# Relative-position attention with routed experts: the own key tile's far value and the order of the band in the first pass

**Profile.** One profiled execution on the slowest core, in us unless ns is written; L12 is line 12 of the kernel. 1 busy time (PEld: TensorE's weight loads), 2 busy tenths in 40 slices (PEclk: granted clock), 3 DMA queues, 4 the chain that ended last, 5 costly groups with the idle time before them and its releaser, 6 DMA issues. The chain is left out here.

```text
span 2954.5 us, 57935 instructions
## 1 busy us (share of the span) xinstructions
PE 2699.4 (91%) x24582; PEld 1326.1 (45%) x24582; DVE 1784.5 (60%) x2807; ACT 1381.3 (47%) x2572; POOL 633.5 (21%) x1308
## 2 busy tenths in 40 slices
PE   7779999999999999999999999899999659998996
PEld 4334344434434343444445344444433346675665
DVE  5576777777677777767777777777675222322112
ACT  3313555455455645555564555555456312223231
POOL 4330211122132112212221221222122201112112
PEclk9857999999999999999999999999999869999998
DMA  4920100110021002001100100110000221002000
GB/s 121 202 62 5 33 19 2 24 39 2 2 41 22 2 20 39 6 2 37 26 2 16 37 12 2 34 29 2 9 2 1 61 77 47 8 8 72 0 15 15
DMA packets 116758, 85.19 MB, mean 29 GB/s; under 512 B 64462, under 2 KB 111922, under 8 KB 116498
## 3 DMA queue, kind: packets, MB, share of 16 engines
q1 hardware_dynamic: 116498, 81.48, 12.0%
HBM read 54.06 MB, written 26.90 MB: 27 GB/s over the span
## 5 line engine op out<-in xcount | busy, mean ns | idle before, releaser
L814 ACT ACTIVATE pr<-st_ps 128x512 f32<-128x512 f32 x2048 | 1095.4, 597 | 820.3 <-PE st_ps L737 460.3
L888 DVE TENSOR_REDUCE mx<-sc_ps 128x1 f32<-128x1024 f32 x1024 | 1237.6, 1222 | 398.6 <-PE sc_ps L668 231.6
L862 POOL COPY pw<-pr 32x128 f32<-32x128 f32 (+2 forms) x1136 | 455.9, 401 | 1659.2 <-ACT pr L814 1600.3
L737 PE MATMUL st_ps<-qs,ks 105*128 105x512 bf16 (+9 forms) x2560 | 648.2, 345 | 88.5 <-ACT pr L814 60.7
L668 PE MATMUL sc_ps<-ks,qs 105*128 105x512 bf16 (+7 forms) x2304 | 671.7, 359 | 8.9 <-DVE mx L888 5.7
L756 PE MATMUL o_ps<-pr,vs 128*17 128x512 f32 (+9 forms) x5120 | 560.9, 526 | 0.1
L737 PEld LDWEIGHTS st_ps<-qs,ks 102*128 102x128 bf16 (+1 forms) x2560 | 189.9, 99 | 546.5 <-ACT pr L814 340.8
L668 PEld LDWEIGHTS sc_ps<-ks,qs 105*128 105x128 bf16 (+1 forms) x2304 | 219.9, 99 | 227.8 <-DVE mx L888 33.8
L1245 PE MATMUL hp_ps<-x1t,w1s 128*128 128x512 f32 x512 | 234.6, 613 | 20.4 <-ACT hid L1304 13.8
L679 PE MATMUL sc_ps<-ident,bt 128*32 128x96 f32 (+2 forms) x6016 | 246.6, 234 | 0.0
L1256 PE MATMUL op_ps<-w2s,hid 128*128 128x256 f32 x1024 | 223.6, 379 | 0.0
(11 more groups left out here) (159 smaller groups left out, 1345.8 us busy)
## 6 DMA issues: line engine op xcount, KB each, us to landing
qs<-q_parts SPq DMA_DIRECT2D x48, 256.0 KB, 4.1
ks<-k_parts SPq DMA_DIRECT2D x48, 256.0 KB
q_parts<-parts SPq DMA_DIRECT2D x32, 192.0 KB, 3.1
k_parts<-parts SPq DMA_DIRECT2D x32, 192.0 KB, 3.1
v_ones<-vst SPq DMA_DIRECT2D x8, 576.0 KB, 4.1
vs<-v_ones SPq DMA_DIRECT2D x8, 576.0 KB, 4.2
xn<-in_L_attn_hidden_states SPq DMA_DIRECT2D x8, 512.0 KB, 5.5
attended<-on SPq DMA_DIRECT2D x8, 512.0 KB, 3.8
```

Source lines behind the costliest of these rows:

```text
L737: mm = pe.matmul(st[:, u % RING, a - CH * c:e - CH * c], ks[0:rows, buf, h, P * kt:P * kt + P], qs[0:rows, buf, c, h, a - CH * c:e - CH * ...
L814: act.activation(pr[:, s % RING, h, :], st[:, u % RING, :], ACT.Exp).then_inc(s_exp, 1)
L862: pool.tensor_copy(pw[dst:dst + k, :, :, q // EDGE % TPC, q // P], pr[src:src + k, s % RING, :, q - CH * c:q - CH * c + EDGE]).then_inc(s_ ...
L888: dve.tensor_reduce(mx[:, TPC * h + i, half:half + 1], sc[:, j % 2, :], AX.X, ALU.max).then_inc(s_dtk, 1)
```

**Old kernel.**

- Time, median of 3: 2952.63 us (2950.0 to 2953.6)
- Profiled execution: time, span: 2956.17 us, 2954.5 us
- TensorE busy: 2699.4 us (91%)
- VectorE busy: 1784.5 us (60%)
- ScalarE busy: 1381.3 us (47%)
- GpSimd busy: 633.5 us (21%)
- Mean granted clock of TensorE: 0.944 of full speed

**Reference program.**

```python
# x: (2, 2048, 256), 16 heads of 16; rel_k, rel_v: (41, 16)
idx = clip(pos[None, :] - pos[:, None], -20, 20) + 20
attn1 = einsum('bhqd,bhkd->bhqk', q, k)
attn2 = einsum('bhqd,qkd->bhqk', q, rel_k[idx])
attn  = softmax((attn1 + attn2) / 4)
w1 = einsum('bhqk,bhkd->bhqd', attn, v)
w2 = einsum('bhqk,qkd->bhqd', attn, rel_v[idx])
out = (w1 + w2) @ Wo.T + bo
```

**Modification.** In the first pass the own key tile's 128 columns now belong to the right wide product, for all 128 queries, and the two products on 64 rows are gone. The band holds the difference to the right far value there, so its quarters get 64, 96, 128 and 128 columns in place of 64, 96, 96 and 64; the two corners of 32 columns stay. The band follows both banks' wide products of the job. In the second pass the far value changes at the end of the key tile (`place` is P in `scores`) and not at its middle. The line of relative terms becomes a single one, one more block of the band is copied from PSUM, and its last corner is written by VectorE alone, times a triangle `lower` that GpSimd makes once.

```diff
-    eng.tensor_scalar(line[:, 0, 0:far0], line[:, 0, 0:far0], first, last, ALU.add, ALU.subtract)
-    eng.tensor_scalar(line[:, 0, far0:o + MR], rel[:, 0:NREL - 1], last, None, ALU.subtract)
-    eng.tensor_scalar(line[:, 0, LINE - MR:LINE], rel[:, 1:MR + 1], first, None, ALU.subtract)
-    eng.tensor_scalar(line[:, 1, 0:MR - 1], rel[:, MR + 1:NREL - 1], last, None, ALU.subtract)
-    eng.tensor_scalar(line[:, 1, o - MR + 1:o + MR + 1], rel[:, 1:NREL], first, None, ALU.subtract)
-    chain.link(eng, eng.tensor_scalar(line[:, 1, o + MR + 1:LINE], line[:, 1, o + MR + 1:LINE],
-                                      last, first, ALU.add, ALU.subtract))
+    eng.tensor_scalar(line[:, 0:MR], rel[:, MR + 1:NREL], last, None, ALU.subtract)
+    eng.tensor_scalar(line[:, MR:o - MR], line[:, MR:o - MR], first, last, ALU.add, ALU.subtract)
+    eng.tensor_scalar(line[:, o - MR:o + MR + 1], rel[:, :], last, None, ALU.subtract)
+    chain.link(eng, eng.tensor_scalar(line[:, 2 * P - 1 - MR:2 * P - 1], rel[:, 0:MR], first, None, ALU.subtract))
...
-def column_pieces(kt, c):
-    cut = min(max(P * kt + HALF, CH * c), CH * (c + 1))
+def column_pieces(kt, c, place):
+    cut = min(max(P * kt + place, CH * c), CH * (c + 1))
...
+def near_keys(n, i, half):
+    qt = TPC * (n % QC) + i
+    q0 = P * qt
+    own = [(0, q0, 64, qt, EDGE), (1, q0, 96, qt, 2 * EDGE), (2, q0, P, qt, 3 * EDGE), (3, q0, P, qt, 4 * EDGE)]
+    beside = [(0, q0 - EDGE, EDGE, qt - 1, 5 * EDGE), (3, q0 + P, EDGE, qt + 1, 0)]
+    return [one for one in own + beside if 2 * CH * half <= one[1] < 2 * CH * (half + 1)]
...
-    moves = [(own[EDGE:2 * EDGE], flat[EDGE:2 * EDGE]), (own[HALF:P], flat[HALF:P])]
+    moves = [(own[0:EDGE], flat[EDGE:2 * EDGE]), (own[EDGE:2 * EDGE], flat[EDGE:2 * EDGE]), (own[HALF:P], flat[HALF:P])]
...
             def maxima(job, j):
...
-                    for a, e, rows in ((max(lo, 0), min(hi, q0), K_LEFT), (max(lo, q0 + P), hi, K_RIGHT)):
+                    for a, e, rows in ((lo, min(hi, q0), K_LEFT), (max(lo, q0), hi, K_RIGHT)):
                         if e > a:
                             mm = pe.matmul(bank[:, a - lo:e - lo], qs[0:rows, buf, c, h, P * i:P * i + P], ks[0:rows, buf, h, a:e],
                                            start=fresh, stop=True, skip_group_check=True)
                             fresh = False
-                    if lo <= q0 < hi:
-                        for p0, rows in ((0, K_RIGHT), (HALF, K_LEFT)):
-                            pe.matmul(bank[p0:p0 + HALF, q0 - lo:q0 + P - lo], qs[0:rows, buf, c, h, P * i + p0:P * i + p0 + HALF],
-                                      ks[0:rows, buf, h, q0:q0 + P], start=False, stop=True, skip_group_check=True)
-                    for quad, a, n_k, kt, col in ((0, q0, 64, qt, 32), (1, q0, 96, qt, 64), (2, q0 + 32, 96, qt, 96),
-                                                  (3, q0 + 64, 64, qt, 128), (0, q0 - 32, 32, qt - 1, 160),
-                                                  (3, q0 + P, 32, qt + 1, 0)):
-                        if lo <= a < hi:
-                            mm = pe.matmul(bank[EDGE * quad:EDGE * quad + EDGE, a - lo:a - lo + n_k],
-                                           bt[:, kt // TPC, h, kt % TPC, col:col + EDGE], ident[:, a - P * kt:a - P * kt + n_k],
-                                           start=False, stop=True, skip_group_check=True, tile_position=(0, EDGE * quad))
-                mm.then_inc(s_job, 1)
+                return mm
+            def corrected_maxima(job, j):
+                _, n, h, i, half = job
+                q0 = P * (TPC * (n % QC) + i)
+                for quad, a, n_k, kt, col in near_keys(n, i, half):
+                    mm = pe.matmul(sc[EDGE * quad:EDGE * quad + EDGE, j % 2, a - 2 * CH * half:a - 2 * CH * half + n_k],
+                                   bt[:, kt // TPC, h, kt % TPC, col:col + EDGE], ident[:, a - P * kt:a - P * kt + n_k],
+                                   start=False, stop=True, skip_group_check=True, tile_position=(0, EDGE * quad))
+                return mm
...
+            def whole_job(j):
+                mm = job_on_pe(j)
+                if near(j):
+                    mm = corrected_maxima(JOBS[j], j)
+                mm.then_inc(s_job, 1)
...
             for s in range(STEPS):
+                mine = len(steps[s])
                 scores(s, 0)
                 scores(s, 1)
-                mine = len(steps[s])
-                for i in range(mine):
-                    if i == 1:
-                        scores(s, 2)
-                        scores(s, 3)
-                    if i == 2:
-                        sums(s - 1)
-                    job_on_pe(j)
-                    j += 1
-                if mine < 2:
-                    scores(s, 2)
-                    scores(s, 3)
-                if s and mine < 3:
-                    sums(s - 1)
+                if mine:
+                    whole_job(j)
+                scores(s, 2)
+                scores(s, 3)
+                if mine >= 2:
+                    whole_job(j + 1)
+                if s:
+                    sums(s - 1)
+                for i in range(2, mine):
+                    whole_job(j + i)
+                j += mine
...
             def take(j):
...
-                    for dst, src in moves[:-1]:
-                        dve.tensor_copy(dst, src)
-                    dve.tensor_copy(*moves[-1]).then_inc(s_dtk, 1)
+                    for dst, src in correction_moves(bt, sc[:, j % 2, :], batch, k, 1):
+                        ins = dve.tensor_copy(dst, src)
+                    if k == P // KSTEP - 1:
+                        for dst, src in last_corner_moves(bt, sc[:, j % 2, :], batch):
+                            n = dst.shape[1]
+                            ins = dve.tensor_tensor(dst, src, lower[:, :].unsqueeze(1).to_broadcast([EDGE, n, MR]), ALU.mult)
+                    ins.then_inc(s_dtk, 1)
```

More of the change, by code:

```diff
@@ L69, in score_lines @@
     first, last = rel[:, 0:1], rel[:, NREL - 1:NREL]
-    chain.link(eng, eng.memset(line[:, :, :], 0.0))
+    chain.link(eng, eng.memset(line[:, :], 0.0))
     o = P - 1
-    far0 = o - MR
-    eng.tensor_scalar(line[:, 0, 0:far0], line[:, 0, 0:far0], first, last, ALU.add, ALU.subtract)
-    eng.tensor_scalar(line[:, 0, far0:o + MR], rel[:, 0:NREL - 1], last, None, ALU.subtract)
-    eng.tensor_scalar(line[:, 0, LINE - MR:LINE], rel[:, 1:MR + 1], first, None, ALU.subtract)
-    eng.tensor_scalar(line[:, 1, 0:MR - 1], rel[:, MR + 1:NREL - 1], last, None, ALU.subtract)
-    eng.tensor_scalar(line[:, 1, o - MR + 1:o + MR + 1], rel[:, 1:NREL], first, None, ALU.subtract)
-    chain.link(eng, eng.tensor_scalar(line[:, 1, o + MR + 1:LINE], line[:, 1, o + MR + 1:LINE],
-                                      last, first, ALU.add, ALU.subtract))
+    eng.tensor_scalar(line[:, 0:MR], rel[:, MR + 1:NREL], last, None, ALU.subtract)
+    eng.tensor_scalar(line[:, MR:o - MR], line[:, MR:o - MR], first, last, ALU.add, ALU.subtract)
+    eng.tensor_scalar(line[:, o - MR:o + MR + 1], rel[:, :], last, None, ALU.subtract)
+    chain.link(eng, eng.tensor_scalar(line[:, 2 * P - 1 - MR:2 * P - 1], rel[:, 0:MR], first, None, ALU.subtract))
 def value_lines(eng, chain, line, rel):
@@ L147, in project @@
         relv = sb("relv", [HD, NREL], F32)
-        linek = sb("linek", [HD, 2, LINE], F32)
+        linek = sb("linek", [HD, LINE], F32)
         linev = sb("linev", [HD, 2, P], F32)
-        restk = sb("restk", [HD, 2, LINE], F32)
-        partk = sb("partk", [HD, PARTS, 2, LINE], BF16)
+        restk = sb("restk", [HD, LINE], F32)
+        partk = sb("partk", [HD, PARTS, LINE], BF16)
         turned = sb("turned", [P, 2, HP], F32)
@@ L207, in tables @@
                 for r, part in enumerate(K_PART):
-                    sp.dma_start(t["line"][HD * r:HD * (r + 1), :, :], partk[:, part, :, :]).then_inc(s_table, 16)
+                    sp.dma_start(t["line"][HD * r:HD * (r + 1), :], partk[:, part, :]).then_inc(s_table, 16)
                 sp.wait_ge(s_mix, 1)
@@ L398, in tables @@
                 score_lines(dve, chain, linek, relk)
-                split_parts(dve, chain, [partk[:, i, :, :] for i in range(PARTS)], restk[:, :, :], linek[:, :, :])
+                split_parts(dve, chain, [partk[:, i, :] for i in range(PARTS)], restk[:, :], linek[:, :])
                 dve.memset(t["tiny"][0:1, 0:1], 0.0).then_inc(s_line, 1)
@@ L517, in correction_moves, with last_corner_moves @@
         return moves
-    moves = [(own[EDGE:2 * EDGE], flat[EDGE:2 * EDGE]), (own[HALF:P], flat[HALF:P])]
-    skip = max(0, P - MR - r0)
+    moves = [(own[0:EDGE], flat[EDGE:2 * EDGE]), (own[EDGE:2 * EDGE], flat[EDGE:2 * EDGE]), (own[HALF:P], flat[HALF:P])]
+    return moves
+def last_corner_moves(bt, pair, batch):
+    src = pair.rearrange("p (r c h i) -> p c h i r", c=QC // 2, h=HG, i=TPC)
+    here = QC // 2 * batch
+    moves = []
     for i in range(TPC):
@@ L523, in correction_moves @@
```

(43 more changed lines are left out.)

**Predicted.** The prediction took TensorE to bound the attention stage. Per tile, -0.18 us (64-row products), +0.053 (wide columns) and +0.10 (band) gave -0.027 us, times 512 -14 us: 2939 us, range 2900 to 2957.

**Outcome.** The edit saved 2.6% of the run time.

The changed kernel takes 2878.93 us (median of 4 runs, 2870.81 to 2885.88) against 2953.11 us for the kernel before: ratio of the means 0.9735, 95% interval 0.9685 to 0.9785. That is 74 us less, five times the forecast 14 us, and outside the range.

The account below looks back on a forecast made before the run.

Parts of the forecast that it names:

- forecast 14 us: Whole kernel: -0.027 us per query tile times 512 tiles, -14 us, giving about 2939 us; faster by over 0.2%: chance 0.72.
- What sets the pace: Attention stage: TensorE busy 1766.23 of 1850 us, so about 95% of its stream's change can reach the end.
- The price of one tile: First pass, each of 512 tiles: -0.18 us for 64-row products, +0.053 wide columns, +0.10 band, -0.027 us in all.
- the longer band: Band's longest quarter goes from 96 to 160 columns; quarters run side by side, the longest counts: +0.107 us per tile.
- other way to a faster kernel: Band's time set by its number of records, further columns costing nothing: -0.127 us x 512, 2888 us.
- 96 further columns one after the other: Band: if each product adds its columns one after the other, the 96 further columns cost 0.08 us.
- way to a slower kernel: Long quarters delay the next product, gap stays, band +0.16 us: +0.04 us x 512, 2973 us; slower by over 0.2%: 0.12.
- The new place of the band: Band behind both wide products: delays VectorE's maximum slightly but removes no work; no gain counted.
- The generalisation from one sample: First pass: the sum per tile, -0.027 us, was multiplied by 512 query tiles to give -14 us.

**Why the prediction was wrong.**

**What sets the pace: right.** TensorE was taken to bound the attention stage, and it still is 91% busy. Most of what its stream lost reached the end: in the profiled pair it was busy 93 us less, and the time fell by 82 us.

**The price of one tile: right, for a quarter of the tiles.** The prediction took off 0.18 us for the two 64-row products, added 0.053 us for 128 more wide columns and 0.10 us for the longer band, -0.027 us in all. First jobs of a step whose own keys lie in the job's first bank went from 0.975 to 0.948 us, just that. The band alone went from 0.31 to 0.42 us (976.54 to 976.96 in the trace after), so that its term was good as well: the quarters run side by side and the longest counts. The prediction's other way to a faster kernel, a band bound by its number of records and free to grow, gave 2888 us, near the measured time; but the band did grow, so that nearness is luck. Two of its side sums don't follow from their terms: 96 further columns one after the other at four cycles each are 0.16 us and not 0.08, and in its way to a slower kernel a gap that stays gives 0.106 us for each tile (0.053 + 0.16 - 0.107), about 3007 us and not 2973.

**The new place of the band: wrong, and this was the miss.** The prediction said that moving the band behind both wide products "removes no work" and counted nothing for it. It had seen a gap of about 0.07 us at the change to the 64-row products, but took it as theirs alone. The move removes no work, but it removes changes of TensorE's product width (how many of its 128 columns a product uses). The main cause of the 74 us is that each job's products now run as one full-width stretch followed by one stretch in quarters, which the sums, in quarters too, overlap. In second jobs of a step (the ones that sums follow) with the own keys in the job's first bank five changes became two, and job and sums together went from 2.074 to 1.809 us. In first jobs with the left corner in the other bank, also five to two, 1.245 us became 0.947 us. The number that shows it: with one empty full-width product between the band and the sums of 276 jobs, two changes more in each, the changed kernel took 2954.01 us; with the same product ahead of the band, no change more, it took 2890.86 us, 63.2 us less.

The Trainium skill, TensorEngine Tiling (Array Packing), section Tiling Modes, Key Properties, says that changing the tiling mode drains TensorE. The traces agree that a change costs time, about 0.1 us: 0.095 us where one was added with the same products (the band moved, the 64-row products kept), 0.230 us (2.070 against 1.840) where the empty product behind the band made two more. The second figure holds the lost overlap of band and sums as well, and no run separates the two. As an estimate, the first-pass jobs with a band lose 960 changes, 96 us at 0.1 us each, and their columns cost 27 us more (512 times 0.053 us for the wide product and 0.107 for the band, less 0.107 for the 64-row products), which leaves 69 us; the measured times of the single kinds of job add up to 72 us.

**The 64-row products: needed, but small alone.** With the far value changed and the band left between the banks the kernel took 2945.6 us; with the band moved and the 64-row products kept, 2938.06 us. The two gains, 8 and 15 us, don't add up to 74. The kinds of jobs show why: while 64-row products stand between the wide ones, moving the band turns full, 64, 32, full into full, 64, full, 32, full, and first jobs become 0.095 us slower (0.975 to 1.070). Only without them do the wide products of both banks run as one. By the jobs' times the parts save 16 and 32 us, the whole 72 us.

**The generalisation from one sample: wrong.** The sum was read from one job and multiplied by 512. The rows read lay in jobs of the kind that gained least but one; the neighbouring job in the same trace, followed by the sums, showed the full product and the lone corner of 0.3 us between the band and the sums.

**Not foreseen, and only partly explained: the clock.** One product in every trace marks where the maxima of a chunk of queries are complete. That point for the second chunk parts the start from the rest, and the last chunk's ends the attention's first pass. In the profiled runs:

| Kernel | start, to the second chunk's maxima, us | from there to the last chunk's, us | of this at 1.2 GHz, us |
|---|---|---|---|
| before | 315.0 | 1950.4 | 75 |
| changed | 295.3 | 1887.9 | 51 |
| far value alone | 296.5 | 1952.8 | 99 |
| place of the band alone | 306.9 | 1941.4 | 123 |
| empty product behind the band | 293.2 | 1967.6 | 85 |
| empty product ahead of it | 297.1 | 1903.0 | 75 |

So some 20 of the profiled pair's 82 us lie in the start. Between 160 and 260 us the granted clock was 0.52 before and 0.72 after. It was 0.53 with the 64-row products kept and the band moved, and 0.71 to 0.76 in the three other kernels without 64-row products. Most of the 20 us comes with the lost 64-row products (18.5 us with the far value alone, 8.1 us with the place alone); whether by the clock, and how, no run separates. The other 62.5 us lie behind the start. TensorE spent 24 us less at half its clock there, which is worth at most 12 us; the rest, 50 us or more, is left to the shorter jobs. The clock also goes most of the way to explain why the parts gain so little alone: behind the start the far value alone saved nothing and the place alone 9 us, with 24 and 48 us more at half clock, worth at most 12 and 24 us. What lowers the clock there stays open. That the empty product behind the band brought the time back to just that of the kernel before is chance: its start is 22 us shorter, the rest 17 us longer.

**What to carry to other kernels.**

Look at the order in which full-width and column-tiled products follow each other on TensorE, and join those of one tiling, also across what belongs to different jobs; a product of a few columns between others of another width costs more than its columns (32 columns took 0.18 us, where 64 more columns in the band took 0.11). When a change moves instructions in a stream that sets the pace, time each kind of surrounding in which they occur, from start to start, before multiplying by a count. A part of a change that seems worth little alone can be what lets another part pay, so the parts are to be run alone and together.

**What the runs showed of the hardware.**

- A change of product width cost about 0.1 us at 2.4 GHz: 0.095 us for one added with the same products, 0.230 us for two together with the lost overlap of band and sums. Two removed around a corner of 32 columns gave 0.276 us; of this about 0.05 us is the corner, which then ran beside the band (an estimate from the 0.11 us for 64 more columns of the band). A corner of 32 columns (two records) between two full products held TensorE 0.18 to 0.19 us.
- Products in different quarters started out of program order: the sums' first record at 978.13, the band's last pair, ahead of them in the program, at 978.20. The Trainium skill, TensorE: Matmul & The Clock Gate, Part 3, The mechanism, has matmuls strictly in order at start and end; the starts in this trace differ from that, and the measurement decides.
- A mean of the granted clock doesn't tell where it is low: with the far value alone the mean was 0.948 against 0.944 before, yet one of the stretches where the kernel moves on to new heads ran at 0.94 in place of 0.98 and took 80.40 in place of 78.15 us.
